# The last blocks' rounding moved from GpSimd's pairs of additions to VectorE's 8-bit integers

### What is the reference?

```python
x = x + xattn(layernorm(x), context)        # 16 heads of 128
h = layernorm(x); res = bf16(h)
h = mx_layernorm(res)
h = mx_quant(h) @ mx_quant(W1).T + b1       # 256 -> 1024
h = mx_gelu(h)                              # the "middle", 1024 wide
h = mx_quant(h) @ mx_quant(W2).T + b2       # 1024 -> 256
x = x + bf16(res + h)

def mx_quant(x):                            # groups of 32
    amax = max(abs(x_group))
    scale = 2 ** (floor(log2(amax)) - 6)
    return clip(round(x / scale), -128, 127) * scale
```

### What was edited?

The late block late_b and the middles of blocks 1 and 3 are rounded by VectorE into 8-bit integers and multiplied back, as blocks 2 and 4 already were; block 0's middle and late_a stay with GpSimd. GpSimd loses six operations of 128x1024 here. VectorE gets three more of that size and one more small constant operation for each of the three blocks; block 3's second product is now done ahead of block 4's constants. The constants of blocks 1 and 3 that multiply into integers lie in PSUM, late_b's in SBUF.

```diff
-        ON_DVE = (2, 4)
+        ON_DVE = (1, 2, 3, 4)
...
-        b_tmp, b_quant = wv_l[:].bitcast(F32)[:, 0:FF], wv_l[:].bitcast(BF16)[:, 2 * FF:3 * FF]
+        b_quant = wv_l[:].bitcast(BF16)[:, 2 * FF:3 * FF]
+        b_whole = wv_l[:].bitcast(I8)[:, 0:FF]
...
         def d_add_of(d):
             per = FF // GROUP
-            return rows_bank[:, (3 + d // 2) * per:(4 + d // 2) * per] if d in ON_DVE else d_gconst_of(2, d)
+            return rows_bank[:, (3 + d) * per:(4 + d) * per] if d in ON_DVE else d_gconst_of(2, d)
...
# GpSimd's list
                 d_power(1, 2, d_fa2, d_fp2)
-                g_up(late_b, b_tmp, b_const[2])
                 d_h_rounds(2)
-                g_back(late_b, b_tmp, b_const[2])
-                d_g_rounds(1)
                 result(late_a, late_turn, 1)
-                d_g_rounds(3)
                 result(late_b, late_turn, 2)
...
# VectorE's functions
-                    quantise_constants(dve, gq_step, late_b.value * GQ_STEPS + 1, *b_const)
+                    integer_constants(dve, gq_step, late_b.value * GQ_STEPS + 1, *b_const)
+
+                def late_whole():
+                    dve.wait_ge(gq_step, (late_b.value + 1) * GQ_STEPS + 1)
+                    dve.tensor_tensor(grouped(b_whole), grouped(act_out[:]), per_group(b_const[2]), ALU.mult).then_inc(d_grv, 1)
+
+                def late_quantised():
+                    dve.wait_ge(d_grv, 1)
+                    dve.tensor_tensor(grouped(b_quant), grouped(b_whole), per_group(b_const[3]), ALU.mult).then_inc(gq_done, 1)
...
-                        dve.wait_ge(d_grv, 1 + ON_DVE.index(d))
+                        dve.wait_ge(d_grv, 2 + ON_DVE.index(d))
...
# VectorE's list
                 d_h_quantised(2)
                 d_mid_constants(2)
-                ff_quantised(late_b, gq_pool, b_tmp, b_const[3], b_quant, gq_done)
+                late_whole()
+                late_quantised()
+                d_g_rounds(1)
                 d_g_quantised(1)
                 d_g_rounds(2)
                 d_g_quantised(2)
                 late_residual(late_a, 1)
                 d_mid_constants(3)
+                d_g_rounds(3)
+                d_g_quantised(3)
                 d_mid_constants(4)
                 d_residual(0)
                 late_residual(late_b, 2)
                 d_g_rounds(4)
                 d_residual(1)
-                d_g_quantised(3)
                 d_g_quantised(4)
                 d_residual(2)
                 d_residual(3)
```

### What did one profiled run look like?

The page is one execution under the profiler, slowest core; times in us unless marked ns, Lnnn a source line. Parts: engine busy times, 40 slices in busy tenths (PEclk is TensorE's granted clock), DMA queues, the critical chain, the costliest instruction groups (busy, mean ns, idle before and its releaser), DMA issues.

```text
span 1041.5 us, 25210 instructions
## 1 busy us (share of the span) xinstructions
PE 1002.2 (96%) x9679; PEld 673.7 (65%) x9679; DVE 887.2 (85%) x2067; ACT 562.5 (54%) x854; POOL 664.9 (64%) x784
## 2 busy tenths in 40 slices
PE   7888999999999999999999999999999999999886
PEld 6745666666666666666666666666666666666644
DVE  5988887788888888898888988898888988898787
ACT  2644445555655555555655555555655556555454
POOL 2144554557767776777767776777767766556564
PEclk9999999999999999999999999999999999999998
DMA  9434333332334333433334343533333342332201
GB/s 351 141 81 110 54 65 65 65 65 54 70 69 70 72 77 63 80 66 73 70 68 72 72 78 61 81 68 72 70 70 69 62 68 44 54 57 48 51 6 36
DMA packets 221943, 77.19 MB, mean 74 GB/s; under 512 B 202929, under 2 KB 218881, under 8 KB 221313
## 3 DMA queue, kind: packets, MB, share of 16 engines
q1 hardware_dynamic: 221664, 75.54, 35.8%
q10 hardware_dynamic: 160, 0.04, 0.0%
HBM read 22.06 MB, written 4.19 MB: 25 GB/s over the span
## 4 chain that ended last, share of the span: by engine, by line
PE 80%; DVE 8%; POOL 3%; issue 2%; ACT 1%; DMA 0%; POOLq 0%; DVEq 0%; SPq 0%
PE bank L988 29%; PE bank L1074 14%; PE bank L1039 14%; PE bank L1025 8%; PE bank L1057 8%; PE bank L1098 2%; PE bank L1160 2%; PE bank L1170 2%; POOL scores L1652 0%; DVE gram_row L2176 0%; PE bank L1141 0%; DVE v_l L1822 0%; PE bank L1245 0%; DVE a_l L2052 0%; DVE q_l L2007 0%
## 5 line engine op out<-in xcount | busy, mean ns | idle before, releaser
L1402 ACT ACTIVATE q_h<-bank,vecs 128x512 f16<-128x512 f32 x128 | 87.9, 687 | 198.6 <-PE bank L988 198.5
L2052 DVE SCALAR_TENSOR_TENSOR a_l<-bank,vecs,a_h 128x512 f16<-128x512 f32 x124 | 92.8, 748 | 73.6 <-ACT a_h L1436 73.6
L1074 PE MATMUL bank<-wo_h,a_h 128*128 128x256 f16 x480 | 130.8, 273 | 1.3 <-issue 1.1
L1074 PE MATMUL bank<-wo_h,a_l 128*128 128x256 f16 x480 | 130.8, 273 | 0.0
L1074 PE MATMUL bank<-wo_l,a_h 128*128 128x256 f16 x480 | 130.8, 273 | 0.0
L1652 POOL TENSOR_TENSOR scores<-scores,row_max 128x512 f32<-128x512 f32 x63 | 65.7, 1042 | 93.2 <-DVE row_max L2029 93.2
L1663 POOL TENSOR_TENSOR scores<-scores,row_inv 128x512 f32<-128x512 f32 x63 | 65.6, 1042 | 71.3 <-DVE row_inv L2058 71.2
L1424 ACT ACTIVATE k_h<-bank,vecs 128x512 f16<-128x512 f32 x128 | 87.5, 683 | 37.8 <-PE bank L988 37.7
L2035 DVE SCALAR_TENSOR_TENSOR k_l<-bank,vecs,k_h 128x512 f16<-128x512 f32 x128 | 95.3, 744 | 14.0 <-ACT k_h L1424 13.9
L1057 PE MATMUL bank<-p_T,v_h 128*128 128x128 f16 x1024 | 100.4, 220 | 4.3 <-issue 4.3
L1025 PE MATMUL bank<-k_h,q_h 128*128 128x64 f16 x1024 | 103.6, 193 | 0.5 <-issue 0.4
(11 more groups left out here) (383 smaller groups left out, 3177.0 us busy)
## 6 DMA issues: line engine op xcount, KB each, us to landing
x_ring<-in_x_dram SPq DMA_DIRECT2D x32, 128.0 KB, 2.7
inputs<-in_ctx_dram SPq DMA_DIRECT2D x30, 128.0 KB, 2.3
out_dram<-y_out SPq DMA_DIRECT2D x27, 128.0 KB, 1.7
raw_k<-in_L_xattn_ki_w_dram SPq DMA_DIRECT2D x4, 512.0 KB, 6.1
raw_q<-in_L_xattn_q_w_dram SPq DMA_DIRECT2D x4, 512.0 KB, 10.7
raw_v<-in_L_xattn_vi_w_dram SPq DMA_DIRECT2D x1, 2048.0 KB, 18.6
factors<-f_block SPq DMA_DIRECT2D x112, 16.0 KB, 1.8
x_ring<-in_L_xattn_nq_s_dram SPq DMA_DIRECT2D x1, 1024.0 KB, 10.3
```

The source lines that it names most:

```text
L1074: mm = pe.matmul(bank_o[:, 0:DIM], a[:, quad % 2, h, s * P:(s + 1) * P], w[:, head * DIM:(head + 1) * DIM], start=h == 0 and i == 0, stop= ...
L1402: act.activation(q_h[:, j % 2, :, half], product_bank(j, "q")[:].rearrange("p (b t) -> p b t", t=SEQ), ACT.Identity, bias=vecs[:, j:j + 1] ...
L2052: dve.scalar_tensor_tensor(a_l[:, (u - 1) % 2, s, :], product_bank(j, "a")[:], value_bias(j), a_h[:, (u - 1) % 2, s, :], ALU.add, ALU.subt ...
```

### How fast was the old version?

| what | us |
|---|---|
| median of 3 runs (lowest, highest) | 1041.69 (1041.03, 1043.21) |
| the profiled execution's own time | 1043.62 |
| its span in the trace | 1041.5 |
| VectorE's last 8-bit product (block 4's middle) ends, in that span | 1033.64 |
| GpSimd's addition or subtraction on a 128x1024 middle, each | 1.91 |
| VectorE's operation on a 128x1024 middle, each, mostly | 1.21 |
| VectorE's constant operation of 128x32, where GpSimd is idle | 0.17 to 0.20 |

### What was predicted before the run?

VectorE was taken to set the pace behind the last head. Holds of 5.8 us removed less 3.9 us of added work, with the tail unchanged, gave 1.9 us less: 1039.8 us, with a range of 1038.6 to 1041.2 us.

### Did it help?

The edit hardly moved the run time (-0.27%).

| | before | after |
|---|---|---|
| median, us (19 runs each, in one session) | 1042.91 | 1040.06 |
| lowest to highest, us | 1041.03 to 1046.32 | 1037.56 to 1043.75 |
| the profiled execution's own time, us | 1043.62 | 1039.26 |
| its span, us | 1041.5 | 1037.1 |
| VectorE: from the start of late_b's group maxima to the end of block 4's last product, us | 28.72 | 27.16 |

The ratio of after to before is 0.9973 (95% interval 0.9963 to 0.9982), so 2.85 us less by the medians and 1.9 to 3.9 us by the interval.

The account below looks back on a forecast made before the run.

Parts of the forecast that it names:

- a change within 0.2%: Whole kernel: time within 0.2% of before, chance 0.52; faster by over 0.2% 0.42, slower by over 0.2% 0.06.
- What sets the pace: Behind the last head, 1006 to 1033.64 us: VectorE has almost no idle time; TensorE and ScalarE mostly wait for it.
- The holds: Five VectorE instructions, lengthened inside GpSimd operations of 1.91 us that go, become short again, giving back 5.8 us.
- The rival that VectorE had only waited for GpSimd's results: VectorE's stretch: with GpSimd's six operations put back and nobody waiting, time stays at 1040 us, ratio 0.997; no chance given.
- The price: VectorE's list: three added 128x1024 operations cost some 3.6 us and three small ones 0.3 us.
- The tail: After block 4's last VectorE product: both down products follow one behind the other, as slowly as before, 1.89 and 1.80 us.
- The strongest way to the other side: VectorE's long instructions: only half of 5.8 us returns, 2.9 us against 3.9 us added, giving 1042.7 us; no chance given.

### Why the prediction came near: right about the holds, wrong about the tail

The prediction was 1.9 us less, 1039.8 us, out of 5.8 us of holds taken away and 3.9 us of products added, with nothing won or lost in the tail; measured were 1040.06 us and 2.85 us less by the medians. That the time came within 0.3 us is in part luck. The forecast started from 1041.69 us, the median of three runs, where 19 runs gave 1042.91; and it was 0.3 us above the gain in VectorE's stretch from late_b's group maxima to block 4's last product (1.56 us) and 1 us below the gain of the medians. It also held a change within 0.2% for likelier (0.52) than a gain above it (0.42), and the medians came out 0.27% apart.

The main cause of the gain is that GpSimd's six operations of 128x1024 are gone and no longer hold VectorE's instructions, that is, no longer make them last longer where both run at once: 5.80 us of such holds went, and 4.24 us of work came. With the six put back on a buffer that nobody reads, and all of the 8-bit work kept, VectorE's stretch grew by 3.61 us, all of it in four VectorE instructions, and the kernel took 1.0013 of the time before (0.9996 to 1.0030), where the change without them took 0.9973 (0.9963 to 0.9982).

- **What sets the pace.** It said that VectorE does, behind the last head, up to block 4's last product. Right: in eight traces (three of before, two of after, three of variants), the stretch from late_b's group maxima to that product repeated to 0.02 us for the same kernel (28.72, 28.74, 28.72 before, 27.16, 27.16 after), whatever TensorE's clock did beside it.
- **The holds.** It said that five VectorE instructions were longer than their kind because GpSimd's additions ran, and would be short again, for 5.8 us. Right in mechanism and size: after, the instructions in their places took 0.18 to 0.28 us and 1.22 us, 5.80 us less. The rival that VectorE had only waited for GpSimd's results has no place in the run with the six operations put back, since it waited for none of them there. One reading was loose: it said that each of the five lies inside a GpSimd operation of 1.91 us. The product of 2.70 us (from 1017.45 us) starts inside one that ended at 1019.07 and goes on for its own 1.1 us behind it, and the operation beside the constant of 0.65 us took 2.28 us.
- **The price.** It took 3.6 us for three products and 0.3 for three constants. This term was mis-sized by 0.3 us: it was 4.24 us, 3.8 for the products and 0.44 for the constants. The step from a product to the next is 1.14 us, but 1.25 us where the second waits for the first, and the second of each added pair does; block 3's first product waits for its constants as well, 0.21 us instead of 0.09. The own gain in VectorE's stretch was 5.80 - 4.24 = 1.56 us, not 1.9.
- **The tail.** It said that the last two down products would run as slowly as before, 1.89 and 1.80 us. This step failed, as it took one execution's clock for a property of the kernel. In two traces of the changed kernel they took 1.04 and 1.05 us, and 1.91 and 1.91 us, with tails of 6.50 and 8.21 us; three traces of the kernel before had 7.86, 7.54 and 7.49 us. That both products stand one behind the other after block 4's transposes was right. From the start of the stretch to the end of the span the changed kernel took 33.66 and 35.37 us, the kernel before 36.58, 36.28 and 36.21.
- **What is open.** At equal mean clock the changed kernel is 1.56 us faster (standard error 0.22), the very gain of VectorE's stretch. The medians say 2.85 us, and their interval of 1.9 to 3.9 us does not hold 1.56; the ratio of a second session was 0.9976 (0.9963 to 0.9989), which 1.56 us (0.9985) would fit. By the recorded runs the mean clock was 0.0006 higher with the change, worth some 0.6 us. Whether the change brings that, or the executions happened to have it, the eight traces do not tell: with the change's VectorE work three of four had a short tail, with the kernel before none of three.

The strongest way to the other side, that only half of the holds would go away, did not happen.

### What carries over to other kernels?

Where VectorE sets the pace, compare each of its instructions with the same form elsewhere in the trace. One that is several times longer, and ends just after a GpSimd operation, is being held, and its excess is what moving GpSimd's work away can return; the moved work then has to cost less than that on VectorE, counted from start to start with its waits. Before moving anything, look at which instructions run beside GpSimd: a pair of the same two GpSimd operations cost 2.19 us beside one set of neighbours and 0.22 us beside another. For gains of 1 to 2 us at the end of a kernel, compare a stretch between two named instructions over several traces, and not the spans, which TensorE's clock moves by as much.

### What did the runs show of the hardware?

- A hold depends on VectorE's operands. Held, for up to the length of the GpSimd operation beside them, were products with both inputs in SBUF and small constants read from SBUF and written to it: a 128x32 constant took 1.84 us for 0.18, a 128x512 product 2.05 for 0.68, a 128x1024 product 2.77 for 1.22. Not held were products whose group constants lie in PSUM, 1.22 us beside GpSimd operations of 1.98 us, a reduction, with one input, 1.21 us, and a 128x32 constant read from SBUF and written to PSUM, 0.18 us at 1017.36 us of the kernel before, beside a GpSimd operation that ran from 1017.16 to 1019.07. The Trainium skill, page "SBUF — State Buffer", section "🔬 SBUF: two separate sides", states that VectorE and GpSimd share a pair of ports, locked for a whole instruction, and that VectorE needs it for two inputs in SBUF or in a mode that uses both ports; the products and the reductions here agree with that, and in which mode the small constants ran no run here shows.
- The hold goes the other way too. GpSimd's addition on 128x512 took 1.96 us after the change (at 1008.24 us) beside a VectorE product with both inputs in SBUF that had started 0.17 us earlier, and 1.05 us at 1000.62.
- So the cost of GpSimd's work is not its time. Block 3's two additions on a middle cost VectorE 0.70 + 1.49 = 2.19 us in the kernel before, and the two unused ones at the same place in GpSimd's list 0.22 us, since a pair of products with constants in PSUM had come to stand beside them.
- A spell of half clock can be good luck. In two executions of the changed kernel VectorE's stretch took the same 27.16 us. Where the half-clock spell fell behind VectorE's work (1020 to 1026 us), TensorE was idle for only 0.87 us ahead of the tail and ran it at full clock; where TensorE had the full clock from 1012 to 1030 us, it was idle for 3.39 us and went through the tail at half. That the idle time made the difference is argued from these two, not shown.
